# Early-fusion transformer: the patch embedding through sorted and transposed image rows, and the scan's B and C rows by transfers of their own

## The edit

Embedding: three images are a group. A transfer brings 126 rows of 14336 bytes (image, channel, patch row), each a whole strip of 16 pixel rows. GpSimd sorts each strip by patch column. TensorE transposes 28 blocks of 128 pixels, four to a bank in three banks; ScalarE and VectorE copy the banks out in turn. An image then takes 6 matmuls of 196 columns with a full contraction of 128, read in runs of 14 neighbouring words, and VectorE puts the result in token order while it adds the positions. The memsets and the shifted copies go. Scan: B and C of a step are two transfers; B is requested five steps ahead and waits for GpSimd's product of the step four earlier alone, C three steps ahead and waits for VectorE's product alone.

The lines removed from the embedding stand in the kernel above and are left out here.

```diff
-        XW = G * IMG
...
+        XR = 3
+        PIX = PS * IMG
+        ROWS = CH * G
+        GROUPS, REST = divmod(B, XR)
+        LOOPS = (GROUPS - XR) // XR
+        assert PS == 16 and GROUPS % XR == 0 and REST == 1
+        HALVES = 2
+        FILL = 4
+        FILLS = HALVES * G // FILL
+        EV_ACT, EV_DVE = (FILLS + 1) // 2, FILLS // 2
+        pixels = carve(XR, PIX)
+        pixS = carve(XR, PIX)
+        pixT = carve(XR, HALVES * G, XR * ROWS)
+        wconv = carve(CH * HALVES, D)
...
+        def evacuated(eng, g, k):
+            if k % 2 == 0:
+                eng.wait_ge(s_evac_act, g * EV_ACT + (k // 2 + 1))
+            else:
+                eng.wait_ge(s_evac_dve, g * EV_DVE + (k // 2 + 1))
         with nc.Block() as block:
             @block.gpsimd
...
+                def sort(j, q, g, n=XR):
+                    pool.wait_ge(s_xl[j], q * 16 + 16)
+                    if not isinstance(g, int) or g >= XR:
+                        pool.wait_ge(s_turned, g * FILLS - (XR - 1) * FILLS)
+                        passed(pool)
+                    for half in range(HALVES):
+                        part = slice(half * (PIX // HALVES), (half + 1) * (PIX // HALVES))
+                        pool.tensor_scalar(pixS[0:n * ROWS, j, part].rearrange("p (x i w) -> p x i w", x=G, w=PS),
+                                           pixels[0:n * ROWS, j, part].rearrange("p (i x w) -> p x i w", x=G, w=PS),
+                                           1.0, 0.0, ALU.mult, ALU.add).then_inc(s_sorted, 1)
+                for j in range(XR):
+                    sort(j, 0, j)
+                with pool.Fori(0, LOOPS) as it:
+                    for j in range(XR):
+                        sort(j, it + 1, it * XR + (j + XR))
+                sort(0, LOOPS + 1, GROUPS, REST)
             @block.sync
             def _(sp):
+                pix = x.rearrange("b c (g i) w -> (b c g) (i w)", i=PS)
+                def load(j, g, n=XR):
+                    src = pix[bass.ds(g * (XR * ROWS), n * ROWS)]
+                    sp.dma_start(pixels[0:n * ROWS, j], src).then_inc(s_xl[j], 16)
+                load(0, 0)
+                sp.dma_start(wconv, conv_w.rearrange("(r p) n -> p r n", p=P)).then_inc(s_wl, 16)
...
+                load(1, 1)
+                load(2, 2)
+                with sp.Fori(0, LOOPS) as it:
+                    for j in range(XR):
+                        sp.wait_ge(s_sorted, it * (XR * HALVES) + (j + 1) * HALVES)
                         passed(sp)
+                        load(j, it * XR + (j + XR))
+                sp.wait_ge(s_sorted, LOOPS * XR * HALVES + HALVES)
+                load(0, GROUPS, REST)
             @block.tensor
             def _(pe):
+                pe.sem_inc(s_emb, XR * XR)
                 pe.wait_ge(s_init, 4)
+                def turn(j, g, n=XR):
+                    for k in range(FILLS):
+                        half = (k * FILL + FILL - 1) // G
+                        if k == 0 or k * FILL - 1 < half * G:
+                            pe.wait_ge(s_sorted, g * HALVES + (half + 1))
+                        if k >= XR:
+                            evacuated(pe, g, k - XR)
+                        elif not isinstance(g, int) or g > 0:
+                            evacuated(pe, g - 1, k + FILLS - XR)
+                        bank = (j * FILLS + k) % XR
+                        for m in range(FILL):
+                            r = k * FILL + m
+                            last = pe.transpose(ps[:, bank, m * n * ROWS:(m + 1) * n * ROWS],
+                                                pixS[0:n * ROWS, j, r * P:(r + 1) * P], ident[0:n * ROWS, 0:n * ROWS])
+                        last.then_inc(s_turned, 1)
+                def embed(j, g, n=XR):
+                    evacuated(pe, g, FILLS - 1)
+                    evacuated(pe, g, FILLS - 2)
+                    for b in range(n):
+                        pe.wait_ge(s_hemb, g * XR + (b + 1))
+                        for r in range(CH * HALVES):
+                            c, half = divmod(r, HALVES)
+                            last = pe.matmul(ps[:, 3 + b, 0:NP], wconv[:, r, :],
+                                             pixT[:, j, half * G:(half + 1) * G, (b * CH + c) * G:(b * CH + c + 1) * G],
+                                             start=(r == 0), stop=(r == CH * HALVES - 1))
+                        last.then_inc(s_emb, 1)
+                turn(0, 0)
+                pe.wait_ge(s_wl, 16 * 5)
...
+                with pe.Fori(0, LOOPS) as it:
+                    for j in range(XR):
+                        if j + 1 < XR:
+                            turn(j + 1, it * XR + (j + 1))
+                        else:
+                            turn(0, it * XR + XR)
+                        embed(j, it * XR + j)
+                for j in range(XR):
+                    g = LOOPS * XR + j
+                    if j + 1 < XR:
+                        turn(j + 1, g + 1)
+                    else:
+                        turn(0, g + 1, REST)
+                    embed(j, g)
+                embed(0, GROUPS, REST)
+            def take(eng, copy, counted, j, g, ks, n=XR):
+                for k in ks:
+                    eng.wait_ge(s_turned, g * FILLS + (k + 1))
+                    eng.wait_ge(s_emb, g * XR + XR)
+                    bank = (j * FILLS + k) % XR
+                    copy(pixT[:, j, k * FILL:(k + 1) * FILL, 0:n * ROWS],
+                         ps[:, bank, 0:FILL * n * ROWS].rearrange("p (m r) -> p m r", m=FILL)).then_inc(counted, 1)
             @block.scalar
             def _(sc):
+                def copy(to, at_):
+                    return sc.activation(to, at_, ACT.Copy)
+                evens = range(0, FILLS, 2)
+                take(sc, copy, s_evac_act, 0, 0, evens)
+                with sc.Fori(0, LOOPS) as it:
+                    for j in range(XR):
+                        take(sc, copy, s_evac_act, (j + 1) % XR, it * XR + (j + 1), evens)
+                for j in range(XR):
+                    take(sc, copy, s_evac_act, (j + 1) % XR, LOOPS * XR + j + 1, evens, XR if j + 1 < XR else REST)
             @block.vector
             def _(dve):
+                dve.sem_inc(s_hemb, XR)
+                odds = range(1, FILLS, 2)
+                def place(g, n=XR):
+                    for b in range(n):
+                        dve.wait_ge(s_emb, g * XR + (XR * XR + b + 1))
+                        dst = h[:, bass.ds(g * (XR * NT) + b * NT, NT)]
+                        dve.tensor_tensor(dst[:, 1:NT].rearrange("p (y x) -> p y x", x=G),
+                                          ps[:, 3 + b, 0:NP].rearrange("p (x y) -> p y x", x=G),
+                                          posb[:, 1:NT].rearrange("p (y x) -> p y x", x=G), ALU.add).then_inc(s_hemb, 1)
+                take(dve, dve.tensor_copy, s_evac_dve, 0, 0, odds)
+                dve.wait_ge(s_wl, 16 * 5)
...
+                dve.tensor_copy(h3[:, :, 0:1], posb[:, 0:1].rearrange("p (a b) -> p a b", b=1).broadcast_to((P, B, 1)))
+                with dve.Fori(0, LOOPS) as it:
+                    for j in range(XR):
+                        take(dve, dve.tensor_copy, s_evac_dve, (j + 1) % XR, it * XR + (j + 1), odds)
+                        place(it * XR + j)
+                for j in range(XR):
+                    g = LOOPS * XR + j
+                    take(dve, dve.tensor_copy, s_evac_dve, (j + 1) % XR, g + 1, odds, XR if j + 1 < XR else REST)
+                    place(g)
+                place(GROUPS, REST)
@@
...
+        s_crep = [sem(f"s_crep{i}") for i in range(RING)]
...
@@
...
-        AHEAD, SPREAD = 2, 3
+        AHEAD, SPREAD_B, SPREAD_C = 2, 5, 3
...
@@
...
                 yield "step", 0, n
-                for name, far in (("spread", SPREAD), ("ahead", AHEAD), ("decay", 1)):
+                for name, far in (("spread_c", SPREAD_C), ("spread_b", SPREAD_B), ("ahead", AHEAD), ("decay", 1)):
...
                     elif inner:
@@
             run(first, ((c, 0, 0) for c in INNER))
             run(first, ((c, 1, 0) for c in CONV))
             run(first, ((c, 2, 0) for c in NORMS if OFFSET[c] == 3))
-            run(first, (("spread", 0, n) for n in range(SPREAD)))
+            run(first, (("spread_b", 0, n) for n in range(RING)))
+            run(first, (("spread_c", 0, n) for n in range(SPREAD_C)))
             run(first, (("ahead", 0, n) for n in range(AHEAD)))
+            run(first, (("spread_b", 0, n) for n in range(RING, SPREAD_B)))
             run(first, (("decay", 0, 0),))
             run(first, ticks3(norms=True, conv=True, inner=True, post=False))
             with eng.Fori(0, (PAIRS - 2) // LAP) as it:
@@
...
                         sp.dma_start(to[k], dbc[2 * NS * k:2 * NS * k + 2 * NS]).then_inc(s_bout[u[1]], 16)
-                def spread_bc(u, n):
+                def spread_b(u, n):
                     if n == 0:
                         sp.wait_ge(s_bout[u[1]], VC(u, 2))
```

(69 more changed lines are left out.)

## The computation

```python
# x (64, 3, 224, 224), txt (64, 32, 128), float32
patches = x.reshape(B, 3, 14, 16, 14, 16).transpose(0, 2, 4, 1, 3, 5).reshape(B, 196, 768)
h = concat([cls, patches @ conv_w + conv_b], axis=1) + pos_embed      # 197 tokens of 128
for i in range(4):                       # transformer layers, 8 heads of 16
    h = h + attention(layernorm(h)) @ proj_w[i] + proj_b[i]
    h = h + gelu(layernorm(h) @ fc1_w[i] + fc1_b[i]) @ fc2_w[i] + fc2_b[i]
h = concat([layernorm(h), txt], axis=1)                               # 229 tokens
# selective state space layer, 16 states, in both directions, on xn = layernorm(layernorm(h))
xin, z = split(xn @ W_proj)
def direction(u):
    u = softplus(causal_conv(u))
    dt, Bm, Cm = split(u @ W_x, [32, 48])
    delta = softplus(dt @ W_dt + b_dt)
    # per state n: s = exp(delta*A[n])*s + delta*Bm[n]*u;  y += Cm[n]*s
    return y + u * D
h = h + (direction(xin) + flip(direction(flip(xin)))) * silu(z) + layernorm(h)
h = h + (gelu(layernorm(h) @ tril(W1).T + b1) @ tril(W2).T + b2)             # along the features
```

## Where the time went without the edit

| what | value |
|---|---|
| time, median of 3 | 5409.01 us (5408.01 to 5409.48) |
| profiled execution, own time | 5402.89 us |
| its span | 5401.1 us |
| TensorE busy | 4734.3 us, 88% |
| VectorE busy | 4210.1 us, 78% |
| ScalarE busy | 3728.4 us, 69% |
| GpSimd busy | 1800.1 us, 33% |
| DMA | 692.06 MB, mean 128 GB/s |

### Profiler output for the unedited kernel

One profiled execution on the slowest core, in us unless ns is written; L12 is line 12 of the kernel. 1 busy time (PEld: TensorE's weight loads), 2 busy tenths in 40 slices (PEclk: granted clock), 3 DMA queues, 4 the chain that ended last, 5 costly groups with the idle time before them and its releaser, 6 DMA issues. The chain is left out here.

```text
span 5401.1 us, 106946 instructions
## 1 busy us (share of the span) xinstructions
PE 4734.3 (88%) x29773; PEld 2747.0 (51%) x29773; DVE 4210.1 (78%) x9915; ACT 3728.4 (69%) x6817; POOL 1800.1 (33%) x1049
## 2 busy tenths in 40 slices
PE   7988999989999989999899999587888788878876
PEld 2325666666666666666666665233333333333332
DVE  2017888878888778888788887299999999999997
ACT  4546777767777767777677777577676767667764
POOL 0001111101111011111111110377777777877775
PEclk9989999999999999999999999699999999999999
DMA  9974444424444334444244443277777777777775
GB/s 108 111 76 60 54 54 53 54 51 54 54 54 53 54 52 54 54 54 54 50 55 54 54 54 42 79 259 257 258 263 258 263 252 258 264 257 258 262 258 217
DMA packets 355956, 692.06 MB, mean 128 GB/s; under 512 B 44407, under 2 KB 290080, under 8 KB 355712
## 3 DMA queue, kind: packets, MB, share of 16 engines
q1 hardware_dynamic: 355712, 689.37, 54.2%
HBM read 523.03 MB, written 11.26 MB: 99 GB/s over the span
## 5 line engine op out<-in xcount | busy, mean ns | idle before, releaser
L1176 POOL TENSOR_TENSOR arena<-arena 128x916 f32<-128x916 f32 x512 | 1089.6, 2144 | 448.8 <-DMA arena<-rows_bc 386.9
L1505 DVE TENSOR_TENSOR_SCAN ps<-ps,arena 128x458 f32<-128x458 f32 x1024 | 1080.9, 1100 | 73.4 <-POOL arena L1176 57.1
L851 DVE TENSOR_REDUCE arena<-ps 128x2 f32<-128x394 f32 (+1 forms) x2048 | 1056.8, 556 | 60.0 <-PE ps L640 52.5
L746 ACT ACTIVATE arena<-ps 128x394 f32<-128x394 f32 (+1 forms) x2048 | 899.6, 491 | 117.4 <-PE ps L661 104.7
L1427 ACT ACTIVATE ps<-arena 128x456 f32<-128x456 f32 x1024 | 645.9, 643 | 477.3 <-DVE ps L1505 476.0
L536 POOL TENSOR_SCALAR arena<-arena 128x788 bf16<-128x788 f32 x128 | 108.5, 847 | 2601.1 <-DVE arena L826 2601.1
L659 PE MATMUL ps<-arena 96*128 96x197 bf16 (+1 forms) x4096 | 806.0, 252 | 46.0 <-DVE arena L866 35.7
L661 PE MATMUL ps<-arena 128*128 128x197 bf16 (+1 forms) x4096 | 801.6, 250 | 0.0
L1303 PE MATMUL ps<-arena,ident 128*128 128x458 f32 x1024 | 537.2, 608 | 249.1 <-DVE arena L1513 247.8
L1513 DVE TENSOR_TENSOR arena<-ps,arena 128x458 f32<-128x458 f32 x1024 | 589.9, 617 | 0.0
L640 PE MATMUL ps<-arena 96*128 96x197 bf16 (+1 forms) x4096 | 537.7, 252 | 7.7 <-DMA arena<-arena 5.9
(11 more groups left out here) (228 smaller groups left out, 7748.4 us busy)
## 6 DMA issues: line engine op xcount, KB each, us to landing
arena<-rows_bc SPq DMA_DIRECT2D x512, 916.0 KB, 4.7
arena<-arena SPq DMA_DIRECT2D x1536, 98.5 KB, 4.2
arena<-in_x SPq DMA_DIRECT2D x192, 196.0 KB, 18.9
out<-arena SPq DMA_DIRECT2D x32, 128.0 KB
rows_bc<-arena SPq DMA_DIRECT2D x64, 57.2 KB
out<-arena SPq DMA_DIRECT2D x32, 101.0 KB
arena<-in_txt SPq DMA_DIRECT2D x32, 32.0 KB, 4.1
arena<-in_L_tok_qkv_w SPq DMA_DIRECT2D x4, 192.0 KB
```

What stands on the lines that cost most here:

```text
L746: sc.activation(probs[0:KT[t], ap, t, 2 * j:2 * j + 2].rearrange("p b n -> p (b n)"), ps[0:KT[t], 2 + j, 0:2 * NT], ACT.Exp).then_inc(sems ...
L851: dve.tensor_reduce(negmax[0:KT[t], ap, t, 2 * j:2 * j + 2], ps[0:KT[t], j, 0:2 * NT].rearrange("p (b n) -> p b n", b=2), AX.X, ALU.max, n ...
L1176: pool.tensor_tensor(flat(inp[:, n % DEEP]), flat(du[:, par]), bcrep[:, n % RING, 0], ALU.mult).then_inc(sems["m_inp"], 1)
L1505: dve.tensor_tensor_scan(ps[:, 2 + k, 0:S2], ps[:, k, 0:S2], inp[:, n % DEEP, k], 0.0, ALU.mult, ALU.add).then_inc(sems["m_scan"], 1)
```

## On the chip

The edit saved 3.2% of the run time.

The median is 5238.15 us (5234.15 to 5241.12), against 5409.24 us before: ratio 0.968, 95% interval 0.9663 to 0.9697, 171 us faster.

What follows compares the result with a forecast made beforehand. The prediction took TensorE to bound the embedding and VectorE the scan. Embedding 335 to 262 us saves 73 us, the scan 40 us, the start is about even: 5296 us from 5409.24, range 5245 to 5355 us.

Steps and rivals of the forecast that it cites:

- the read step sets TensorE's pace: Embedding matmuls: columns read 16 words apart cost 1.67 ns each, columns side by side 0.88 ns.
- TensorE bounds the old embedding: Old embedding: TensorE busy throughout, 0.654 us a pass, 10.46 us for two images, 335 us for all 32 pairs.
- only checked the new ones: New embedding's transfers: a group's 1.8 MB needs 7 us at the scan's 259 GB/s, below TensorE's time.
- the sum for a group of three images: New embedding on TensorE: passes and transposes 11.4 us, 12.3 us allowed with hand-overs, so 262 us for 21.3 groups.
- A pass of 196 columns: New embedding matmul: reads need about 0.17 us, less than the weight load, so charged 0.20 us; 36 passes 7.2 us.
- A transpose: New embedding on TensorE: 0.15 us each, from 84 transposes in 12.6 us; 28 a group add 4.2 us.
- hand-overs through three banks of PSUM: New embedding: allowance that raises a group of three images from 11.4 to 12.3 us.
- 73 us forecast: Embedding stage: saving from 335 us before to 262 us after.
- 40 us forecast: Scan, bound by VectorE: saving counted from GpSimd's wait for B going, and most of VectorE's 57.1 us with it.
- B's rows come early enough: Scan: B is requested two steps earlier, over 7 us against 4.7 us of landing, so GpSimd's 254.1 us wait should go.
- VectorE's time would follow: Scan: with GpSimd's wait for rows gone, most of VectorE's 57.1 us wait for GpSimd's products goes too.

## Looking back

### Why the forecast had the direction right and the size wrong

**What made it faster.** The kernel took 5238.15 us in place of 5409.24 us. The new embedding with the old scan took 5256.83 us against 5411.16 us, the new scan with the old embedding 5398.55 us: about 154 us are the embedding's and 13 us the scan's. The old embedding spent 10.5 us on two images because TensorE read every 16th word, 0.654 us for a pass of 392 columns, and 10.8 us from about 200 us on, behind its transfers; the new one spends 3.10 us on an image, transposes included. The main cause is that it removed two limits at once, TensorE's read pace and slow transfers. With neighbouring columns read in the old embedding the passes fell to 0.346 us, but the kernel took 5405.15 us, since the transfers, each onto 16 partitions, brought two images only every 11.0 us. With the transfers spread over 112 partitions as well, in pieces still of 896 bytes, it took 5240.72 us; with pieces of 12544 bytes but still 16 partitions, 5400.47 us. (These kernels leave the patches wrong, and only their times are read.) And the new kernel with every 16th word read again took 5369.3 us.

**That the read step sets TensorE's pace: right. That TensorE bounds the old embedding: right for its first half only.** TensorE was busy for all of the stretch from 100 to 200 us, before and after. But in the kernel before, the results of two images were placed 10.53 us apart up to 201 us and 10.82 us apart from there to 363 us, and its weight loads waited 20.4 us for ScalarE's copies from 200 to 364 us, against 2.5 us from 40 to 200 us; these copies start 10.84 us apart, each behind a transfer. On the read step: in the new kernel, with only the pattern of the reads changed, twelve passes of 196 columns took 1.99 us for neighbours, 2.02 us for runs of 14, and 3.97 us for every 16th word. By the Trainium skill, "SBUF — State Buffer", section "Door 1: The DMA port swizzle", SBUF serves consecutive accesses to the same 16 bytes at full rate and wants two hits in them. The runs agree, with every 2nd word at 2.09 us. The same note says that up to 4 fp32 can be strided for free; here every 3rd word took 3.13 us and every 4th 4.15 us, and the measurement decides.

**What the forecast did not see: the second wall.** It took the old transfers as free below TensorE's 10.46 us, and only checked the new ones (7 us for three images at 259 GB/s). The trace before had the sign: 111 GB/s at a DMA share of 1.17 (0.74 at 202 GB/s with the same pieces on 112 partitions), and ScalarE's copies waiting for transfers. That it did not harm the sum is luck: the change also brings its transfers onto 126 partitions. The reason is incomplete: by it, a change to the step alone would have been worth about 157 us (an estimate, 32 pairs of images at 10.46 - 5.54 us), and the old kernel with neighbouring columns read measured 6 us. The same section of "SBUF — State Buffer" in the Trainium skill gives 104 GB/s for a transfer to partitions 0 to 15 and 328 GB/s for one to all 128, at 1 MiB. The runs agree on the first, with 110 to 114 GB/s onto 16 partitions; onto 112 they came at 202 GB/s, where the transfers no longer were the limit, so no run here shows the second.

**The failed step: the sum for a group of three images, 12.3 us where 9.31 us was measured,** 3.0 us in each of 21.3 groups, 64 us. Three terms were too large. A pass of 196 columns was charged with the length of its weight load, 0.20 us, and took 0.168 us (36 in 6.04 us, by their starts; 1.2 us a group). The loads last 0.19 us each on average but overlap, and begin every 0.167 us. That is no more than the 0.172 us that 196 columns need at the 0.88 ns of the longer passes, so the loads added nothing to it. A transpose was charged with 0.15 us, from groups of four in the scan stage, and took 3.27 / 28 = 0.117 us in a stream of 28 (0.9 us a group). The 0.15 us held the tail of each group: in the trace before, four took 0.60 us to the modelled end of the last, which alone lasts 0.27 us, and the three steps between them are 0.11 us each. The 0.9 us for hand-overs through three banks of PSUM did not occur: TensorE had no gap in a group. The other 15 us of the 79 us missed (73 us forecast, 152 us in the traces): the old stage, from the first pass to the last placing, took 341.7 us and not the 335 us of its passes alone, since it followed the transfers in its second half; the new one starts 3.9 us earlier (28.3 us against 32.2 us), and its last placing starts 5 us before 21.3 whole groups would be over. The embedding gained some 80 us more than forecast and the scan 27 us less, so part of the first miss is hidden in the 58 us between 5296 and 5238 us.

**The scan: 40 us forecast, 13 us measured.** That B's rows come early enough was right: GpSimd's wait for them went from 386.9 to 47.9 us. That VectorE's time would follow was wrong. Of VectorE's 57.1 us of waiting for GpSimd, 30.4 us stay, one wait of 1 us for each pair of images. They come where GpSimd has the correction of delta, delta and delta*u to make between the products of B: for one pair in the kernel after it works from 4311.13 us to 4334.18 us without a gap, on eight products of B and these three. The other 26.7 us did go, and 25.1 us came back as waits for ScalarE before the norm of the feed-forward part. The chain to it from the gate (y times silu(z)), through TensorE and ScalarE, takes about 11 us either way (4441.0 to 4452.0 us before, 4283.9 to 4294.7 us after; over the 31 pairs of the stage 345.8 us before and 349.3 us after). VectorE waited 19.3 us for GpSimd inside these stretches before and nothing after; a wait taken out there only lets VectorE reach their end sooner. VectorE's idle time in the scan stage was 86.9 us before and 89.3 us after. What did shrink is its busy time, 1804.7 to 1788.6 us, nearly all in the 61 operations that combine two tensors in SBUF (916 elements): 1804 ns to 1548 ns on average, 15.6 us. Such an operation takes longer while GpSimd works, and with B's rows early fewer of them meet one of its products.

### What to carry to other kernels

Before pricing a change to the engine that is busy throughout, price the next wall under it, from a stretch where that one runs unhindered (here the first four pairs of images, requested without a wait). With the two walls 0.3 to 0.5 us apart, faster reads alone gave 6 us where both together gave 171 us. Look at the pace over the whole stage as well: a lead at its start hid the second wall up to 200 us. Let TensorE read float32 so that each 16 bytes give two words, and let a transfer land on many partitions (112 in place of 16 here). Price a stream by the distance between starts, and not by the length of one instruction or by a short group with its tail. A wait removed inside a fixed chain is found again at its end (25.1 us here): look for the next wait on the same engine before counting it.

### What the runs showed of the hardware

- TensorE's read of float32 columns: 2.0 us for 12 passes of 196 with any pattern that takes two words of each 16 bytes, even pairs 128 bytes apart (2.01 us); about 4 us with one word, at steps of 4, 8 and 16 alike; 3.13 us with every 3rd.
- Transfers onto 16 partitions ran at 110 GB/s in pieces of 896 bytes and at 114 GB/s in pieces of 12544 bytes; onto 112 partitions the pieces of 896 bytes came at 202 GB/s, and were not the limit there. The landing took 19.4, 22.9 and 3.5 us after the issue.
- A VectorE operation on two SBUF tensors of 916 elements takes 1.10 us alone, and longer beside GpSimd. In the trace before, of VectorE and then of GpSimd:

```profile
4403.51 1.10 DVE L1495 SCALAR_TENSOR_TENSOR arena<-arena 128x916 f32<-128x916 f32 x1
...
4431.58 2.25 DVE L1495 SCALAR_TENSOR_TENSOR arena<-arena 128x916 f32<-128x916 f32 x1
```

```profile
4401.06 2.13 POOL L1176 TENSOR_TENSOR arena<-arena 128x916 f32<-128x916 f32 x1 [3.99 <-DVE ps L1505]
4406.87 2.13 POOL L1176 TENSOR_TENSOR arena<-arena 128x916 f32<-128x916 f32 x1 [3.67 <-DMA arena<-rows_bc]
```

```profile
4430.73 2.12 POOL L1176 TENSOR_TENSOR arena<-arena 128x916 f32<-128x916 f32 x1 [2.35 <-DVE ps L1505]
4437.72 2.15 POOL L1176 TENSOR_TENSOR arena<-arena 128x916 f32<-128x916 f32 x1 [4.86 <-DMA arena<-rows_bc]
```

The first runs while GpSimd is idle, the second starts when a product of GpSimd has 4432.85 - 4431.58 = 1.27 us to go, and takes 1.15 us more. The same holds for all 61 such operations of the scan stage before: 23 that found GpSimd idle, or within 0.12 us of its end, took 1.10 to 1.11 us, and each of the other 38 took 0.96 to 0.98 us more than GpSimd's product still had to go, 1.13 us over the 1.10 us on average. After the change 31 of the 61 found it idle, and the other 30 took 0.91 us over the 1.10 us, again 0.96 to 0.98 us more than what was left of the product. That is the 15.6 us of VectorE's busy time, and the median of all 64 operations went from 1960 to 1112 ns. By the Trainium skill, "SBUF — State Buffer", section "Who interferes with whom", a VectorE instruction with two SBUF inputs contends with a GpSimd instruction that reads SBUF, and one waits for the other to end. The trace agrees, with the 1.15 us above. It is read from the traces, and the old embedding with the new scan shows the same median of 1112 ns.
